# Four graph-attention layers: a load on another queue, a mean moved, and products split around the tail's maxima and rows

### What does this kernel compute?

```python
h = jnp.maximum(_layernorm(x, axis=-1), 0.0)      # before each layer
# layers 0, 2 (with elu on the result), 3
Wh = h @ W
e = leaky_relu((Wh @ a_src)[:, :, None] + (Wh @ a_dst)[:, None, :], 0.2)
x = x + softmax(where(adj > 0, e, NEG_BIG)) @ Wh
# layer 1, for each of 8 heads
att = where(adj > 0, softmax(leaky_relu(e, 0.2)), NEG_BIG)
x = x + sum_h(avg_w[h] * sigmoid(att @ hW)) + avg_b
```

### Which lines change?

The second half of the first x is loaded through ScalarE's queue and not SyncE's. The copy of the head weights' scores goes from VectorE to ScalarE. The mean of map 1 is summed, and copied, after three products of map 1 and not before the last but one product of map 0; that product is cut in two around `spread_empty`. In the tail, products are cut into parts by target blocks and placed around `spread_max`, `source_row` and `values_half`, `source_row` comes earlier in map l2_b, and one VectorE tile of l3_a changes places with the early `finish_group`. GpSimd's instructions and their order stay as they were.

```diff
--- before.py
+++ after.py
@@ -408,8 +408,6 @@
             sp.dma_start(x[:, 0, 0:TH], x_h[0, :, 0:TH]).then_inc(x_in[0], 16)
             sp.dma_start(w_out[:, 0], w_out_h[:, 0]).then_inc(w_loaded, 16)
             sp.dma_start(w_wide[:, 0, 0:D], w_in_h[:, 0, :]).then_inc(w_loaded, 16)
-            sp.dma_start(x[:, 0, TH:], x_h[0, :, TH:]).then_inc(x_in_rest, 16)
-
             sp.wait_ge(x_in[0], 16)
             sp.dma_start(first_adj, adj_t_h[0:P, :]).then_inc(adj_in[0], 16)
 
@@ -571,12 +569,6 @@
                 dve.wait_ge(adj_signed, jt)
                 nc.vector.tensor_scalar(mask_gt[:, jt, :], mask_ne[:, jt, :], 0.0, None, ALU.max).then_inc(gt_made, 1)
 
-            def copy_wa_heads():
-                dve.wait_ge(wa_done, 2)
-                dve.wait_ge(w_rest_loaded, 16)
-                nc.vector.tensor_copy(w_wide[:, 1:, D:], wa_rest_ps.rearrange("p (l t) -> p l t", t=2))
-                nc.vector.tensor_copy(wa_heads[:], wa_heads_ps.rearrange("p (h t) -> p t h", t=2)).then_inc(wa_copied, 1)
-
             def make_base():
                 dve.wait_ge(heads_loaded, 48)
                 nc.vector.tensor_scalar(half_w[:], avg_w[:], 0.5, None, ALU.mult).then_inc(base_steps, 1)
@@ -1024,7 +1016,6 @@
             for k in range(4):
                 tile(1, k)
             finish_masked(0)
-            copy_wa_heads()
             moments(1, 0)
             centre(1, 0)
             tile(1, 4)
@@ -1108,8 +1099,8 @@
             tile(l2_b, 7)
             late_factor(l3_a)
             tile(l3_a, 0)
+            tile(l3_a, 1)
             finish_group(l2_b, range(EARLY_TARGETS[l2_b]))
-            tile(l3_a, 1)
             tile(l3_a, 2)
             finish_group(l2_b, range(EARLY_TARGETS[l2_b], T))
             tile(l3_a, 3)
@@ -1153,6 +1144,13 @@
                 act.wait_ge(wa_done, 1)
                 nc.scalar.activation(w_wide[:, 0, D:], wa_ps, ACT.Copy).then_inc(wa_copied, 1)
 
+            def copy_wa_heads():
+                act.wait_ge(wa_done, 2)
+                act.wait_ge(w_rest_loaded, 16)
+                act.wait_ge(acc_read, 2)
+                nc.scalar.activation(w_wide[:, 1:, D:], wa_rest_ps.rearrange("p (l t) -> p l t", t=2), ACT.Copy)
+                nc.scalar.activation(wa_heads[:], wa_heads_ps.rearrange("p (h t) -> p t h", t=2), ACT.Copy).then_inc(wa_copied, 1)
+
             def first_map_values(lo, hi):
 
                 act.wait_ge(factor_ready, 1)
@@ -1373,6 +1371,7 @@
                     nc.scalar.activation(z[:, TH * half:TH * half + TH, :].rearrange("p t d -> p (t d)"), aux_a[:, half, :],
                                          ACT.Tanh, scale=-1.0).then_inc(tanh_ready, 1)
 
+            act.dma_start(x[:, 0, TH:], x_h[0, :, TH:]).then_inc(x_in_rest, 16)
             act.dma_start(a_cols[:], a_h).then_inc(w_loaded, 16)
             copy_ht_piece(0, 0, 0)
             copy_wa()
@@ -1387,8 +1386,8 @@
             first_map_values(4, T)
             sign_adj(3)
             copy_mean(0)
+            copy_ht_piece(0, 1, 0)
             sign_adj(4)
-            copy_ht_piece(0, 1, 0)
             sign_adj(5)
             sign_adj(6)
             copy_ht_piece(0, 1, TH)
@@ -1397,11 +1396,12 @@
             exps(1)
             copy_row(1)
             mark_few(0)
-            copy_mean(1)
             for half in range(2):
                 copy_empty(0, half)
             sign_adj(0)
             off_pieces(0, 4)
+            copy_wa_heads()
+            copy_mean(1)
             copy_ht(1, 0)
             off_pieces(4, T)
             head_exps(0)
@@ -1828,14 +1828,15 @@
             for jt in range(T):
                 pe.wait_ge(gt_made, jt + 1)
                 count_neighbours(0, jt)
-            mean(1)
-            products(0, 6)
+            products(0, 6, range(TH))
             for half in range(2):
                 spread_empty(0, half)
+            products(0, 6, range(TH, T))
             add_empty(0)
             products(0, T - 1)
             for k in range(3):
                 products(1, k)
+            mean(1)
 
             pe.wait_ge(acc_read, 2)
             pe.wait_ge(wa_copied, 2)
@@ -1946,50 +1947,54 @@
             turn_half(2, 1, 1)
             products(l2_a, 3, range(TH, T))
             values_half(l2_b, 1)
+            products(l2_a, 4, range(2))
             spread_max(l2_b)
-            products(l2_a, 4)
+            products(l2_a, 4, range(2, T))
             source_row(l2_b)
             mean(l2_b)
             products(l2_a, 5)
             products(l2_a, 6)
             add_empty(l2_a)
             products(l2_a, 7)
-            for k in range(T):
-                products(l2_b, k, range(T if k < EARLY_SOURCES else EARLY_TARGETS[l2_b]))
-                if k == 3:
-
-                    pe.wait_ge(row_ready, 2 * row_step(l2_b))
-                    turn_half(3, 0, 0)
-                if k == 4:
-                    values_half(l3_a, 0)
-                    turn_half(3, 0, 1)
-                    late_products(l2_b, 4, 5)
-                    values_half(l3_a, 1)
-                    spread_max(l3_a)
-                if k == 5:
-                    late_products(l2_b, 5, 6)
-                if k == TURN_AT + 1:
-                    source_row(l3_a)
-                    mean(l3_a)
-                    add_empty(l2_b)
+            early = EARLY_TARGETS[l2_b]
+            for k in range(4):
+                products(l2_b, k)
+
+            pe.wait_ge(row_ready, 2 * row_step(l2_b))
+            turn_half(3, 0, 0)
+            products(l2_b, 4, range(early))
+            values_half(l3_a, 0)
+            turn_half(3, 0, 1)
+            late_products(l2_b, 4, 5)
+            products(l2_b, 5, range(2))
+            values_half(l3_a, 1)
+            products(l2_b, 5, range(2, early))
+            spread_max(l3_a)
+            late_products(l2_b, 5, 6)
+            products(l2_b, 6, range(3))
+            source_row(l3_a)
+            products(l2_b, 6, range(3, early))
+            mean(l3_a)
+            add_empty(l2_b)
+            products(l2_b, 7, range(early))
             late_products(l2_b, 6)
-            for k in range(T):
-                if k == T - 1:
-                    add_empty(l3_a)
+            for k in range(4):
                 products(l3_a, k)
-                if k == 3:
-
-                    pe.wait_ge(row_ready, 2 * row_step(l3_a))
-                    turn_half(3, 1, 0)
-                if k == 4:
-                    values_half(l3_b, 0)
-                    turn_half(3, 1, 1)
-                if k == 5:
-                    values_half(l3_b, 1)
-                    spread_max(l3_b)
-                if k == 6:
-                    source_row(l3_b)
-                    mean(l3_b)
+
+            pe.wait_ge(row_ready, 2 * row_step(l3_a))
+            turn_half(3, 1, 0)
+            products(l3_a, 4)
+            values_half(l3_b, 0)
+            turn_half(3, 1, 1)
+            products(l3_a, 5)
+            values_half(l3_b, 1)
+            products(l3_a, 6, range(3))
+            spread_max(l3_b)
+            products(l3_a, 6, range(3, T))
+            source_row(l3_b)
+            mean(l3_b)
+            add_empty(l3_a)
+            products(l3_a, 7)
             for k in range(T):
                 products(l3_b, k, range(T if k < EARLY_SOURCES else EARLY_TARGETS[l3_b]))
                 if k == EARLY_SOURCES:
```

### Where does the old version spend its time?

One profiled execution on the slowest core, in us unless ns is written; L12 is line 12 of the kernel. 1 busy time (PEld: TensorE's weight loads), 2 busy tenths in 40 slices (PEclk: granted clock), 3 DMA queues, 4 the chain that ended last, 5 costly groups with the idle time before them and its releaser, 6 DMA issues.

```text
span 427.3 us, 6811 instructions; the slowest of 8 cores (425.6 to 427.3 us)
## 1 busy us (share of the span) xinstructions
PE 412.9 (97%) x2511; PEld 266.8 (62%) x2511; DVE 370.8 (87%) x632; ACT 311.3 (73%) x492; POOL 65.3 (15%) x78
## 2 busy tenths in 40 slices
PE   7899999999999999999999999999999999999896
PEld 6898874445545445454554554555545589989896
DVE  4899999899889999686997999988999897869794
ACT  2757569599898999968799799998799315446230
POOL 2066150200000310000000200000500003415150
PEclk9999999999999999999999999999999999999999
DMA  5960023032020222304305033222210200000011
GB/s 149 278 204 2 2 35 121 0 98 67 33 100 1 100 68 80 106 5 143 86 15 149 2 98 107 42 98 67 82 52 4 95 2 2 0 2 2 2 50 51
DMA packets 10113, 27.78 MB, mean 65 GB/s; under 512 B 2400, under 2 KB 3168, under 8 KB 10080
## 3 DMA queue, kind: packets, MB, share of 16 engines
q1 hardware_dynamic: 9936, 27.34, 21.0%
q10 hardware_dynamic: 144, 0.01, 0.0%
HBM read 26.10 MB, written 1.25 MB: 64 GB/s over the span
## 4 chain that ended last, share of the span: by engine, by line
PE 75%; DVE 13%; issue 4%; DMA 1%; ACT 1%; SPq 0%; DVEq 0%
PE ps L1650 42%; PE ps L1658 15%; PE ps L1779 6%; DVE tiles L802 5%; PE ps L1742 3%; PE ps L1541 2%; PE ps L1763 2%; PE ps L1517 1%; DVE stats L600 1%; DVE work_t L905 1%; DMA scale_row<-scales_d 1%; PE ps L1573 1%; DVE x_all L828 1%; DVE work_t L908 1%; DVE x_all L927 1%
## 5 line engine op out<-in xcount | busy, mean ns | idle before, releaser
L1650 PE MATMUL ps<-tiles,v 128*128 128x512 f32 x512 | 227.8, 595 | 0.0
L802 DVE SCALAR_TENSOR_TENSOR tiles<-r_row,batch_cols,mask_gt 128x1024 f32<-128x1024 f32 x127 | 159.2, 1286 | 20.4 <-PE ps L1650 20.3
L1650 PEld LDWEIGHTS ps<-tiles,v 128*128 128x128 f32 x512 | 94.3, 190 | 106.8 <-issue 104.1
L1658 PE MATMUL ps<-v,tiles 128*128 128x129 f32 x768 | 92.0, 277 | 2.4 <-DVE tiles L802 1.8
L1658 PEld LDWEIGHTS ps<-v,tiles 128*128 128x128 f32 x768 | 88.2, 192 | 4.6 <-issue 4.3
L1329 ACT ACTIVATE sign<-r_row,batch_cols 128x1024 bf16<-128x1024 f32 x80 | 84.9, 1137 | 0.7 <-POOL weight_part L528 0.7
L489 POOL TENSOR_TENSOR rstd<-var_eps,minus_half 128x8 f32<-128x8 f32 x8 | 17.2, 2148 | 183.5 <-DVE var_eps L611 104.9
L1779 PEld LDWEIGHTS ps<-w_heads,work_t 128*128 128x128 f32 x256 | 30.7, 192 | 10.5 <-issue 9.5
L802 DVE SCALAR_TENSOR_TENSOR tiles<-r_row,q,mask_gt 128x1024 f32<-128x1024 f32 x28 | 36.2, 1313 | 0.5
L1364 ACT ACTIVATE z<-ps 128x1024 f32<-128x1024 f32 x15 | 15.3, 1020 | 25.8 <-issue 25.6
L1779 PE MATMUL ps<-w_heads,work_t 128*128 128x128 f32 x256 | 31.8, 277 | 1.5 <-DVE work_t L908 1.1
(11 more groups left out here) (183 smaller groups left out, 387.2 us busy)
## 6 DMA issues: line engine op xcount, KB each, us to landing
scale_row<-scales_d SPq DMA_DIRECT2D x16, 512.0 KB, 4.1
r_row<-row_exps_d SPq DMA_DIRECT2D x15, 512.0 KB, 5.0
tiles<-adj_t_in SPq DMA_DIRECT2D x7, 512.0 KB, 12.2
h_t<-row_exps_d SPq DMA_DIRECT2D x6, 512.0 KB, 6.8
scales_d<-scale_t SPq DMA_DIRECT2D x64, 1.0 KB
out<-x_all SPq DMA_DIRECT2D x4, 256.0 KB, 2.0
off<-w_out_in SPq DMA_DIRECT2D x1, 640.0 KB, 12.4
x_all<-x_in SPq DMA_DIRECT2D x2, 256.0 KB, 4.3
```

The lines of the kernel that those rows point to most:

```text
L802: nc.vector.scalar_tensor_tensor(tiles[:, k, :], r_row[:, m % ROWS, :], q_j, mask[:, k, :], ALU.max, ALU.mult).then_inc(tile_ready, 1)
L1650: last = nc.tensor.matmul(acc_t(m, half), v[:, m % 2, k, 0:D], tiles[:, k, half * HALF:(half + 1) * HALF], start=(k == 0), stop=(k == T - 1))
L1658: last = nc.tensor.matmul(acc(m, it, 0, V1), tiles[:, k, it * P:(it + 1) * P], v[:, m % 2, k, 0:V1], start=new_bank, stop=(k == T - 1), sk ...
```

### What were the times without the change?

| | before |
|---|---|
| time, median of 3 runs | 429.57 us (429.48 to 431.53) |
| the profiled execution's own time | 429.22 us |
| its span, slowest core | 427.3 us (cores 425.6 to 427.3) |
| TensorE busy | 412.9 us, 97% |
| VectorE busy | 370.8 us, 87% |
| ScalarE busy | 311.3 us, 73% |
| GpSimd busy | 65.3 us, 15% |
| chain that ended last | TensorE 75%, VectorE 13%, issue 4%, DMA 1%, ScalarE 1% |

### Did it help?

The edit hardly moved the run time (+0.48%).

| | before | after |
|---|---|---|
| time, median of 22 runs | 429.51 us | 431.68 us |
| ratio, 95% interval | | 1.0048 [1.0037, 1.0058] |
| span of the profiled execution, slowest core | 427.3 us | 429.9 us |
| VectorE busy | 370.8 us | 369.5 us |
| GpSimd busy | 65.3 us | 64.3 us |

The forecast was 428.4 us with a range of 426.3 to 430.0 us. The time lies outside, on the slow side. Executions in which the cores of one die show a lower granted clock than those of the other (one of the changed kernel's, at 454.75 us) are left out of every ratio.

The account below looks back on a forecast made before the run. TensorE, busy for 97% of the span, was taken as the bound, so its waits or its feeding chain's count. Start -0.7, middle +2.3, tail with layer 2 -2.7 sum to -1.1 us: 428.4 us, range 426.3 to 430.0 us.

Parts of the forecast that it names:

- the late mean would block the root: Middle: GpSimd's split of the second mean begins at about 46.6 us, takes 5 to 6 us; layer 1's root ends near 54.
- this would cost 2.3 us: Middle: VectorE's multiplication of head scores, at 51.31 us before, waits for the late root; 2.3 us lost.
- the middle's loss would reach the end of the heads whole: Heads: the 2.3 us loss is passed on whole because TensorE sets the pace there.
- the parallel load of x would gain 0.7 us: Start: x's second half goes out beside the first through ScalarE's queue, adjacency loads follow earlier; 0.7 us gained.
- the cut product would bring nothing: Middle: TensorE reaches the first map's end sooner, but VectorE paces the stretch behind; no gain entered in the sum.
- the tail would gain 2.7 us: Layers 2 and 3: product parts fill TensorE's waits, the row goes out earlier; 2.7 us gained, 0.4 in layer 2.
- The strongest other way: GpSimd's split takes about 4 us, costing under 1 us; tail gives 3 us; 426.4 us; chance of faster 0.30.

### Why was the prediction wrong?

The main cause of the slower time is GpSimd's queue. The mean of the second map was copied for GpSimd at 46.7 us and no longer at 35.5 us, and GpSimd split it (6.0 us) before it took the inverse root that layer 1's scores need; VectorE waited 4.35 us for that root, and on the slowest core the heads began 6.3 us later than they would have. With nothing but the root put ahead of the split the kernel took 426.15 us against 431.68 us, a ratio to the kernel before of 0.9943 and not 1.0048; with the mean back in its old place it was 0.9948.

- **That the late mean would block the root: right.** The forecast had the split begin at about 46.6 us, last 5 to 6 us, and the root end near 54 us; it began at 47.06, lasted 6.0 (47.06 to 53.08), and the root ended at 54.70 us. The Trainium skill ("PSUM — Partial Sum Buffer", Engine vs sequencer instructions) states that the queues of ScalarE, VectorE and GpSimd are strict FIFO; the trace agrees: the root's input stood ready from 46.4 us, and the root ran at 53.03 us.
- **That this would cost 2.3 us: wrong, and this is the step that failed.** From 47 to 66 us it cost 6.26 us on the slowest core, and 4.7 to 6.3 us over all eight. Two parts make the 6.26. The first, 3.48 us, is the wait. The forecast's own times (the multiplication of the scores at 51.31 us before, the root's end near 54 us) give 2.7 us and not 2.3; the root ended 0.7 us after that, and the transposition of the scores, which stands ahead of the multiplication, waited for the root too. So the multiplication began at 55.29 us, 3.98 us later. The maxima reached TensorE at 55.93 us and not at 52.58 us, which is 3.35 us later, since before TensorE had still been busy when they were ready; the stage had begun 0.13 us earlier. The second, 2.8 us, was left out of the forecast. TensorE had nothing to do for 3.3 us, its granted clock fell to 0.50 (the lower of its two levels, 1.2 and 2.4 GHz), and the next two products took 3.65 and 2.87 us where they had taken 1.95 and 2.05 us. With 45 unused matmuls filling the wait, both products were back at 1.95 and 2.05 us on all eight cores while VectorE still waited 4.34 us, and the stretch was 2.8 us shorter on the slowest core; on the others the slow clock had cost 1.2 to 2.7 us. The kernel's ratio to the one before was then 1.0018 and not 1.0048. The forecast counted a wait as its length alone.
- **That the middle's loss would reach the end of the heads whole: right.** The lag was 6.13 us at the first head and 6.12 us at the last.
- **That the parallel load of x would gain 0.7 us: wrong in sign.** The forecast allowed too little for the first half. On the slowest core it was read at 4.88 us, 0.71 us later than on that of before; TensorE idled 1.18 us, its first projection took 1.90 us and not 1.13 us, and the core was 0.67 us behind at 22 us. With the load put back the ratio was 1.0020 and not 1.0048, 0.28% less (429.55 us), and the first half was read at 3.42 to 3.73 us on all cores, where kernels with the parallel load on the same chip read it at 3.83 to 5.61 us. The Trainium skill ("DMA: Bandwidth & Descriptors", Queues, rings and completion order) says that the DMA engines go round between the queues that have work, a packet at a time; the later landings agree with it in direction. They are not spread evenly, though: in five executions with the parallel load, one core of each neighbouring pair read it at 4.85 us or later and the other at 4.19 us or sooner, and why is open.
- **That the cut product would bring nothing, since VectorE sets the pace there: too low.** On the slowest cores 0.80 us were gained from 22 to 47 us, about as much as the forecast hoped for from the load. From the last statistics of layer 0 to the reciprocals of the first map it took 18.12 us before (23.30 to 41.42), 17.73 us with the mean put back and the rest of the change (24.30 to 42.03), and 17.36 us in the changed kernel (23.96 to 41.32). So about half came with the mean's move. The other half came with the rest of the change: TensorE's wait for the copy of the spread went from 1.05 to 0.15 us with the product cut in two, but ScalarE's exchange of one copy and one mask, which the diff also has there, was run in no kernel by itself.
- **That the tail would gain 2.7 us: right in mechanism, short in size.** It gained 3.57 us. With only the tail's changes in the kernel before, the time was 425.55 us, a ratio of 0.9922. In the changed kernel VectorE's wait for a row went from 2.13 to 0.19 us, and TensorE's waits for a maximum from 0.70 us and for a tile from 0.57 us to none.

By the terms as measured, +0.67 - 0.80 + 6.26 - 3.57 is +2.56 us, and the spans differ by 2.6 us; the medians of the runs differ by 2.17 us. The strongest other way in the forecast had GpSimd's split at its shortest, about 4 us, and a loss under 1 us; the split took 6.0 us, the top of what the forecast had put down for it.

### What carries over to other kernels?

Before a step is moved later, look at the whole queue of every engine it feeds, small ones too: what stands behind it on that engine moves with it, and GpSimd at 15% busy set the time here. A wait on TensorE of some microseconds is to be priced with the slow products that follow it: here a wait of 3.3 us was followed by 1.2 to 2.8 us of them. And when the slowest of eight cores is the metric, look at all cores for the landing of the first load before a second one is put beside it.

### What did the runs show of the hardware that was not expected?

- The granted clock fell to 0.50 around TensorE's idle 3.3 us on every core of the changed kernel: on the slowest within the idle time, on another only about 1.1 us after the matmuls had resumed (at 54.04 us; the windows show 1.00 up to 55 us and 0.58 from 55 to 56 us). On the slowest it stayed there for some 6 us more (55.9 to about 61.9 us) though TensorE was full; on a third core it was back sooner, at about 57 us, and only the first product was slow (3.52 us, then 2.05 us). The Trainium skill ("TensorE: Matmul & The Clock Gate", Part 1) has the gate at one of two levels, 1.2 or 2.4 GHz, with the lower one for an idle engine; the trace agrees: windows of one or two microseconds show 0.50 and 1.00, and values between them only where the level changes.
- Slow matmuls stand at the start too: the first projection took 1.63 to 2.07 us and not 1.13 us on nine cores of the five executions with the parallel load, always behind an idle time of TensorE of 1.15 us or more. Eleven other cores with such a late x, nine of them with idle times as long, had no slow projection. The records show the lower clock for two of the nine: 0.50 from 9 to 11 us with the root ahead of the split, and from 9 to 12 us with the filled wait. For the seven others, the changed kernel's among them, they show 1.00 though the matmuls were as slow. The durations are the surer sign; that the clock is the cause at the start rests on those two records and is not shown for the changed kernel's own trace.
- One and the same small operation on GpSimd (128x128, the multiplication by the first selector) took 1.45 us where a tile of VectorE had just begun (47.81 us, the tile at 47.48 us), and 0.61 us with the root ahead of the split, where it began between two tiles (49.66 us, the next tile at 49.96 us). The whole split took 6.0 us in the changed kernel and 7.0 us in the kernel before (35.88 to 42.83).
